# The depthwise 5x5 taps in two column phases, a split of x moved to VectorE and ScalarE, and column lines turned on ScalarE

### Which function is being tuned?

```python
def _mffn(x, in_w, dw3, dw5, out_w, fW):
    t = _conv1x1(x, in_w)
    x1, x2 = (t[:, :192], t[:, 192:])
    d1 = _dwconv(x1, dw3)                      # 192 channels, 3x3
    x_gate, x1_2 = (d1[:, :128], d1[:, 128:])
    x2 = _dwconv(x2, dw5)                      # 64 channels, 5x5
    y = jax.nn.gelu(x_gate, approximate=False) * jnp.concatenate([x1_2, x2], axis=1)
    y = _conv1x1(y, out_w)
    ...                                        # 8x8 patches: rfft2, times fW, irfft2
# layer 1
h = xe + _lin_attn(_ln(xe, rn_g, rn_b), row weights)
hc = _ln(h.swapaxes(1, 2), cn_g, cn_b)
h = h + _lin_attn(hc, column weights).swapaxes(1, 2)
f = _ln(h, fn_g, fn_b)
f = jax.nn.gelu(f @ w1.T + b1, approximate=False) @ w2.T + b2
return jnp.moveaxis(h + f, -1, 1)
```

### What does the change do?

In `conv_ffn` the 5x5 channels are kept in DRAM as 32 pairs, with even and odd columns apart. A window holds 3 channel pairs x 20 rows x 2 column phases on 120 partitions, and its outputs are 16 rows x 2 phases x 3 pairs on 96 partitions; each of the two halves of the window takes 3 matmuls of 128 columns. There are 11 such windows for two strips (66 matmuls of 128 columns, where there were 11 windows with 5 matmuls of 256 columns), and 10 windows with 3x3 taps (30 matmuls of 256 columns, where there were 9 windows and 27 matmuls). A round has 11 slots. ScalarE writes the expanded rows in phases, copies each window's result by itself (two went in one copy), and puts the phases of the results together once a strip (`mix`). The stores and loads of the 5x5 channels are in pieces of 520 and 512 bytes on one side. In `line_attention` for columns the copy of lines moves from GpSimd to ScalarE. In `ffn` the high part of x moves from VectorE to ScalarE and the low part from GpSimd to VectorE.

```diff
@@ -60,17 +62,16 @@
 def band_groups():
 
     at = 0
-    order = [("5", 0), ("5", 1), ("3", 0), ("3", 1), ("5", 2), ("5", 3), ("3", 2), ("3", 3), ("5", 4), ("5", 5),
-             ("5", 6), ("5", 7), ("3", 4), ("3", 5), ("5", 8), ("5", 9), ("3", 6), ("3", 7), ("both", 0), ("3", 8)]
-    for kind, n in order:
-        first, count, rows, taps = {"5": (68 + 6 * n, 6, 20, 5), "3": (7 * n, 7, 18, 3), "both": (63, 5, 20, 5)}[kind]
-        yield first, count, rows, at, taps
-        at += 2 * PATCH * count * taps
+    fives = [("5", 3 * n, min(3, 32 - 3 * n)) for n in range(11)]
+    threes = [("3", first, count) for first, count in zip((0, 7, 14, 21, 28, 34, 40, 46, 52, 58), (7,) * 4 + (6,) * 6)]
+    for kind, first, count in [g for pair in itertools.zip_longest(fives, threes) for g in pair if g]:
+        yield kind, first, count, at
+        at += 3 * 16 * count * (4 if kind == "5" else 1)
 
 
 STRIP_PAIRS = PATCH // 2
 BAND_GROUPS = list(band_groups())
-BAND_COLUMNS = max(at + 2 * PATCH * count * taps for _, count, _, at, taps in BAND_GROUPS)
+BAND_COLUMNS = max(at + 3 * 16 * count * (4 if kind == "5" else 1) for kind, _, count, at in BAND_GROUPS)
...
-    n_windows, n_slots, n_groups = HW2 // 16, 10, len(BAND_GROUPS)
-    AHEAD, TOE, NW, ND = 9, 3, 12, 5
-    zeros_sb = sb("zeros", [P, 2 * ZP])
+    n_windows, n_slots, n_groups = HW2 // 16, 11, len(BAND_GROUPS)
+    AHEAD, TOE, NW, ND = 7, 2, 9, 6
+    HP = ZP // 2
     bands_sb = sb("bands", [P, BAND_COLUMNS])
     zx_sb = sb("zx", [P, 2, TR, ZP])
     zy_sb = sb("zy", [P, 2, QR, ZP])
     t_sb = sb("t", [P, 2, 2, TR, ZP])
     acc_sb = sb("acc", [P, 2, 2, QR, W])
-    wide_sb = sb("wide", [P, 2, 2, QR, ZP])
+    wide_sb = sb("wide", [P, 2, SR, ZP])
     win_sb = sb("win", [P, NW, ZP])
-    made_sb = sb("made", [P, ND, 2, W])
+    made_sb = sb("made", [P, ND, W])
+    phased_sb = sb("phased", [P, SR, 2, HW2])
...
             def store_wide(s):
                 sp.wait_ge(s_tc, t_index["wide", s, 1] + 1)
-                at = 2 + SR * (s % per_image)
-                for q in range(2):
-                    sp.dma_start(padded(s // per_image)[:, at + q:at + q + SR - 1:2, :], wide_sb[:, s % 2, q, :, :]
+                b, at = s // per_image, 2 + SR * (s % per_image)
+                sp.dma_start(threes(t23, b)[:, ZP * at:ZP * (at + SR)],
+                             wide_sb[image(0), s % 2, :, :].rearrange("p r x -> p (r x)")).then_inc(wide_out.sem_of(s), 16)
+                for j in range(2):
+                    sp.dma_start(fives(t23, b).rearrange("c (r j x) -> c r j x", j=2, x=HP)[:, 2 * at:2 * (at + SR), j, :],
+                                 wide_sb[C + 32 * j:C + 32 * j + 32, s % 2, :, :].rearrange("p r (f x) -> p (r f) x", f=2)
                                  ).then_inc(wide_out.sem_of(s), 16)
...
             def load_window(n):
-                b, (first, count, rows, _, _) = n // n_groups, BAND_GROUPS[n % n_groups]
+                kind, first, count, _ = BAND_GROUPS[n % n_groups]
+                b, at = image_of(n), first_row(n)
                 if n % n_groups == 0:
-                    s = min(2 * b + 2, n_strips - 1)
+                    s = min(2 * (n // n_groups) + 2, n_strips - 1)
                     for k_last in range(max(s - 1, 0), s + 1):
                         sp.wait_ge(wide_out.sem_of(k_last), wide_out.count(k_last))
                 if n >= NW:
                     sp.wait_ge(s_toe, n - NW + 1)
-                at = 2 * SR * (b % bands_per_image) + (20 - rows) // 2
-                sp.dma_start(win_sb[0:count * rows, n % NW, :],
-                             padded(b // bands_per_image)[first:first + count, at:at + rows, :]
-                             ).then_inc(win_in.sem_of(n), 16)
-
-            def store_made(p):
-                sp.wait_ge(s_made, p + 1)
-                for j in range(2):
-                    b, (first, count, _, _, _) = (2 * p + j) // n_groups, BAND_GROUPS[(2 * p + j) % n_groups]
-                    at = 2 * SR * (b % bands_per_image)
-                    sp.dma_start(d23[b // bands_per_image].rearrange("c (r x) -> c r x", x=W)[
-                                     first:first + count, at:at + 2 * SR, :],
-                                 made_sb[0:2 * SR * count, p % ND, j, :]
-                                 ).then_inc(made_out.sem_of(p), 16)
+                if kind == "3":
+                    src = threes(t23, b).rearrange("c (r x) -> c r x", x=ZP)[first:first + count, at + 1:at + 19, :]
+                    sp.dma_start(win_sb[0:18 * count, n % NW, :], src).then_inc(win_in.sem_of(n), 16)
+                else:
+                    src = fives(t23, b).rearrange("c (r x) -> c r x", x=ZP)[first:first + count, 2 * at:2 * at + 40, :]
+                    sp.dma_start(win_sb[0:40 * count, n % NW, :], src).then_inc(win_in.sem_of(n), 16)
+
+            def store_made(n):
+                kind, first, count, _ = BAND_GROUPS[n % n_groups]
+                b, at = image_of(n), first_row(n)
+                sp.wait_ge(s_made, n + 1)
+                if kind == "3":
+                    to = threes(d23, b).rearrange("c (r x) -> c r x", x=W)[first:first + count, at:at + 16, :]
+                    sp.dma_start(to, made_sb[0:16 * count, n % ND, :]).then_inc(made_out.sem_of(n), 16)
+                else:
+                    to = fives(d23, b).rearrange("c (r x) -> c r x", x=W)[first:first + count, 2 * at:2 * at + 32, :]
+                    sp.dma_start(to, made_sb[0:32 * count, n % ND, :]).then_inc(made_out.sem_of(n), 16)
 
             def load_other(s):
-                for p in range(10 * (s // 2) + 10 - ND, 10 * (s // 2) + 10):
-                    sp.wait_ge(made_out.sem_of(p), made_out.count(p))
+                end = n_groups * (s // 2 + 1)
+                for n in range(end - ND, end):
+                    sp.wait_ge(made_out.sem_of(n), made_out.count(n))
                 if s >= 2:
                     sp.wait_ge(s_h, 2 * (s - 1))
+                if s >= 1:
+                    sp.wait_ge(s_mixed, s)
                 at = SR * W * (s % per_image)
-                sp.dma_start(other_sb[:, s % 2, :, :].rearrange("p r x -> p (r x)"),
-                             d23[s // per_image][:, at:at + SR * W]).then_inc(other_in.sem_of(s), 16)
+                sp.dma_start(other_sb[image(0), s % 2, :, :].rearrange("p r x -> p (r x)"),
+                             threes(d23, s // per_image)[:, at:at + SR * W]).then_inc(other_in.sem_of(s), 16)
+                for j in range(2):
+                    sp.dma_start(phased_sb[C + 32 * j:C + 32 * j + 32, :, :, :].rearrange("p r f x -> p (r f) x"),
+                                 fives(d23, s // per_image).rearrange("c (r j x) -> c r j x", j=2, x=HW2)[
+                                     :, 2 * SR * (s % per_image):2 * SR * (s % per_image + 1), j, :]
+                                 ).then_inc(other_in.sem_of(s), 16)
...
             def band(n):
-                _, count, rows, at, taps = BAND_GROUPS[n % n_groups]
-                p, j, size = n // 2, n % 2, 2 * SR * count
+                kind, _, count, at = BAND_GROUPS[n % n_groups]
+                size = (16 if kind == "3" else 32) * count
+                out, win = ps_toe[n % 2][0:size, :], win_sb[:, n % NW, :]
                 pe.wait_ge(win_in.sem_of(n), win_in.count(n))
-                if j == 0 and p >= 2:
-                    pe.wait_ge(s_made, p - 1)
-                for dx in range(taps):
-                    x = dx + (5 - taps) // 2
-                    last = pe.matmul(ps_toe[p % 2][0:size, W * j:W * j + W],
-                                     bands_sb[0:count * rows, at + size * dx:at + size * dx + size],
-                                     win_sb[0:count * rows, n % NW, x:x + W], start=(dx == 0), stop=(dx == taps - 1))
+                if n >= 2:
+                    pe.wait_ge(s_made, n - 1)
+                for j in range(1 if kind == "3" else 2):
+                    for e in range(3):
+                        matrix = slice(at + size * (3 * j + e), at + size * (3 * j + e + 1))
+                        if kind == "3":
+                            last = pe.matmul(out[:, 0:W], bands_sb[0:18 * count, matrix], win[0:18 * count, e + 1:e + 1 + W],
+                                             start=(e == 0), stop=(e == 2))
+                        else:
+                            last = pe.matmul(out[:, HW2 * j:HW2 * j + HW2], bands_sb[0:40 * count, matrix],
+                                             win[0:40 * count, HP * j + e:HP * j + e + HW2], start=(e == 0), stop=(e == 2))
                 last.then_inc(s_toe, 1)
...
                 for q in range(2):
-                    last = act.activation(wide_sb[:, s % 2, q, 2 * c:2 * c + 2, 2:2 + W],
-                                          ps_t[q][:, :].rearrange("p (r x) -> p r x", x=W), ACT.Copy)
+                    rows = wide_sb[:, s % 2, 4 * c + q:4 * c + q + 3:2, :]
```

(152 more changed lines are left out.)

19 lines of the change are left out of this document (10 added, 9 removed).

### What does the profiler show before the change?

One profiled execution on the slowest core, in us unless ns is written; L12 is line 12 of the kernel. 1 busy time (PEld: TensorE's weight loads), 2 busy tenths in 40 slices (PEclk: granted clock), 3 DMA queues, 4 the chain that ended last, 5 costly groups with the idle time before them and its releaser, 6 DMA issues. The chain is left out here.

```text
span 11068.6 us, 167308 instructions
## 1 busy us (share of the span) xinstructions
PE 10325.9 (93%) x57564; PEld 7042.7 (64%) x57564; DVE 7937.7 (72%) x10976; ACT 5548.0 (50%) x9047; POOL 3710.7 (34%) x3206
## 2 busy tenths in 40 slices
PE   8989998999998999999999999997999899888888
PEld 3339994346665666666666666665888788734444
DVE  7771215874442777777777777777888788889999
ACT  6770003667775444444444444443555455566776
POOL 5660000258885000000000000001333566578887
PEclk9999999999998999999999999998999999999999
DMA  5553233589998777777777777773443333277776
GB/s 168 171 160 80 76 78 103 160 219 308 310 314 276 209 212 210 210 213 213 208 212 213 211 210 210 212 209 117 142 149 138 122 138 138 117 194 202 201 200 187
DMA packets 1329065, 2052.62 MB, mean 185 GB/s; under 512 B 92144, under 2 KB 1068400, under 8 KB 1274736
## 3 DMA queue, kind: packets, MB, share of 16 engines
q1 hardware_dynamic: 1328240, 2041.93, 63.8%
HBM read 1194.79 MB, written 779.67 MB: 178 GB/s over the span
## 5 line engine op out<-in xcount | busy, mean ns | idle before, releaser
L1597 DVE SCALAR_TENSOR_TENSOR conv_ffn()_acc<-conv_ffn()_t,all_w,conv_ffn()_acc 128x1024 f32<-128x1024 f32 x2048 | 2509.7, 1276 | 125.4 <-ACT conv_ffn()_acc L1537 125.4
L1461 PE MATMUL psum<-conv_ffn()_win,conv_ffn()_bands 120*96 120x256 f32 (+1 forms) x10496 | 2493.7, 385 | 0.0
L1461 PEld LDWEIGHTS psum<-conv_ffn()_win,conv_ffn()_bands 120*96 120x96 f32 (+1 forms) x10496 | 1703.7, 167 | 805.7 <-issue 367.0
L1941 POOL TENSOR_TENSOR line_attention(row,)_sq<-line_attention(row,)_ct 128x512 f32<-128x512 f32 x256 | 265.9, 1039 | 4737.2 <-ACT line_attention(row,)_ct L1881 4736.3
L648 PE MATMUL psum<-conv_qk,gram()_g 128*128 128x128 f32 x6144 | 756.0, 280 | 10.4 <-DMA gram()_g<-scratch_glob 10.4
L2301 POOL TENSOR_TENSOR ffn()_lo<-ffn()_z,ffn()_stack 64x512 fp32r<-64x512 f32 x512 | 677.9, 1324 | 250.0 <-POOL ffn()_xlo L2293 204.6
L648 PEld LDWEIGHTS psum<-conv_qk,gram()_g 128*128 128x128 f32 x6144 | 707.4, 192 | 29.2 <-DMA gram()_g<-scratch_glob 12.0
L1546 ACT ACTIVATE conv_ffn()_made<-psum 96x512 f32<-96x512 f32 (+1 forms) x576 | 342.5, 595 | 734.4 <-PE psum L1461 733.6
L676 DVE COPY gram()_qk<-psum 128x512 f32<-128x512 f32 x256 | 176.9, 691 | 722.2 <-PE psum L648 722.2
L1029 POOL TENSOR_TENSOR local_branch(True,)_y<-local_branch(True,)_xg,local_branch(True,)_r 128x512 f32<-128x512 f32 x128 | 162.4, 1268 | 1401.7 <-DVE local_branch(True,)_r L998 1401.7
L1472 PE MATMUL psum<-all_w,conv_ffn()_h 128*128 128x64 f32 x4096 | 519.0, 282 | 116.8 <-DVE conv_ffn()_h L1607 113.6
(11 more groups left out here) (316 smaller groups left out, 23046.2 us busy)
## 6 DMA issues: line engine op xcount, KB each, us to landing
scratch_t<-conv_ffn()_wide SPq DMA_DIRECT2D x256, 520.0 KB, 5.7
conv_ffn()_other<-scratch_d SPq DMA_DIRECT2D x128, 1024.0 KB, 11.7
conv_ffn()_zx<-scratch_z SPq DMA_DIRECT2D x256, 325.0 KB, 6.3
conv_ffn()_win<-scratch_t SPq DMA_DIRECT2D x640, 121.9 KB
conv_ffn()_win<-scratch_t SPq DMA_DIRECT2D x576, 128.0 KB
scratch_z<-project_out()_z SPq DMA_DIRECT2D x128, 520.0 KB, 6.4
conv_ffn()_zy<-scratch_z SPq DMA_DIRECT2D x128, 520.0 KB, 8.6
gram()_g<-scratch_glob SPq DMA_DIRECT2D x256, 258.0 KB, 3.9
```

The lines of the kernel that those rows point to most:

```text
L1461: last = pe.matmul(ps_toe[p % 2][0:size, W * j:W * j + W], bands_sb[0:count * rows, at + size * dx:at + size * dx + size], win_sb[0:count ...
L1597: dve.scalar_tensor_tensor(acc, window(s, o, t), w("dw3")[:, t:t + 1], acc, ALU.mult, ALU.add).then_inc(s_tap, 1)
```

### What were the times without the change?

| | before |
|---|---|
| median of 3 runs | 11060.07 us |
| the profiled execution, own time | 11070.48 us |
| its span | 11068.6 us |
| TensorE (PE) busy | 10325.9 us (93%) |
| VectorE (DVE) busy | 7937.7 us (72%) |
| ScalarE (ACT) busy | 5548.0 us (50%) |
| GpSimd (POOL) busy | 3710.7 us (34%) |
| granted TensorE clock over the span | 0.98 |

### What was expected?

The prediction took TensorE as the limit in conv_ffn (334 of 340 us busy) and VectorE in ffn (1083 of 1100 us). Its sum was 11060 - 370 (conv_ffn) - 40 (column attention) - 30 (ffn) = 10620 us, range 10440 to 10870.

### Did it help?

Run time went up by 9.1%.

The changed kernel takes 12081.55 us (median of 4 runs, 12077.15 to 12086.22), the kernel before 11067.84 us in the same comparison: a ratio of 1.0913, with a 95% interval of 1.089 to 1.0935. It is slower by about 1014 us, far above the range.

What follows compares the result with a forecast made beforehand.

Steps and rivals of the forecast that it cites:

- reading the DMA engines' room off their mean share: In conv_ffn, DMA was taken to need 0.76 x 31.6 = 24 us a strip, leaving TensorE as the limit.
- The strongest way to slower: In conv_ffn, 512- and 520-byte pieces saturate DMA, adding 8 us; strip over 32 us, kernel about 11150 us; slower 0.06.
- The columns saved on TensorE: In conv_ffn, narrower passes at 0.138 us save 3.4 us a strip, 435 us in all, taken as 370.
- Column attention: Moving the line copies to ACT speeds VectorE's result from 642 towards 477 ns; TensorE then limits; about 40 us gained.
- ffn: In ffn, VectorE, the limit, swaps a cast for a dearer subtraction, GpSimd does a third less; 30 us gained, either sign possible.

### Why was the prediction wrong?

The kernel took 12081.55 us where 10620 had been forecast and 11067.84 were taken before. The main cause: the 5x5 windows have 3 channel pairs where they had 6 channels, and the kernel's loads and stores of them walk DRAM channel by channel, so each went over 3 of the 16 DMA engines in place of 6. The phase conv_ffn went from 4054 to 5204 us. Walking the same data row by row, with the band matrices permuted to match and the same data packets, issues and matmuls, brought it to 4055 us and the kernel from 12081.55 to 10902.93 us. The records then hold 14208 more packets of 4 bytes, exactly what transfers over 10 and 16 engines in place of 3 would leave if each has one such packet on every engine that it uses, and no data packet became quicker (58.6 ns before the reordering, 63.2 after it).

- **The step that failed: reading the DMA engines' room off their mean share.** The forecast was that TensorE stays the limit of a strip and its savings are collected. For that it took "0.76 x 31.6 = 24 us a strip" as what DMA needs, so that only 8 us of extra packet time could make it the limit. That is a mean over 16 engines. The first engine had 35.4 us of packet time in a strip of 31.7 us before the change, and 49.2 us after it, if narrow transfers take the same first engines each time; no run shows which engines they take. The mean share fell to 0.64 while the strip grew to 40.7 us. A falling share was a sign of the trouble.
- **The strongest way to slower was named at the right place, for the wrong reason and at a tenth of the size.** It was the DMA engines, but by the pieces of 512 and 520 bytes, at 11150 us. Those pieces are all there in the reordered kernel that takes 10902.93 us. The diff showed the real reason in the shape of the windows, 3 pairs x 40 rows, and the prediction counted packets only.
- **The columns saved on TensorE: right in price, not collected.** The forecast was 0.138 us for a pass of 128 columns and 3.4 us saved a strip (its 14.7 us for 60 wide passes is 14.5 at its own price of 0.242, which makes 3.5). With the transfers of all windows row-first the passes cost 0.135 us (292.6 us for 2169 of them) and 0.258 us (253.8 us for 984 wide ones), so that two strips take 132 x 0.135 + 60 x 0.258 = 33.3 us for 39.7 us, 3.2 us a strip. In that kernel conv_ffn is 156 us shorter than before, not 370: a strip takes 30.45 us with TensorE busy for 28.6 of them, and what holds it there is open. The whole kernel then takes 10758.45 us, inside the range of the forecast, though made up otherwise: less from conv_ffn and more from ffn. In the kernel as changed the saving was worth nothing, because TensorE was no longer the limit.
- **TensorE's clock fell with the waits.** As TensorE waited, its granted clock in conv_ffn fell from 0.99 to 0.83 (between its levels of 2.4 and 1.2 GHz), and it was busy for 33.2 us a strip (2039.56 of 2500 us, x 40.7) where 28.7 us were enough at 0.95. The clock follows the waits: it was back at 0.95 once the reordering had shortened them. Nor was it the limit: in a run with 12 slots for ScalarE's copies of window results in place of 6, TensorE was busy for 8% less time and the kernel took as long.
- **ScalarE's waits pointed at the wrong thing.** ScalarE waited half the time for a store to free one of the slots for window results. Twelve slots in place of six gave 12069.31 us: the wait moved to a load. Six windows in place of ten in the kernel before cost nothing (11076.93 us). Stores issued by ScalarE gave 261 us of the 1014 that were lost.
- **Column attention: 28 us gained for a forecast of 40, by another way.** The forecast said that VectorE's result, 642 ns for columns against 477 ns for rows, was slowed by GpSimd's copies. With the copies gone it takes 647 ns, so they weren't what slowed it. Other operations did get shorter: the scaling of the keys went from 1019 to 305 ns and the step before it (the kernel function of keys and queries) from 1046 to 438 ns. Both read two tiles of SBUF, where the result reads PSUM and one tile. That they gave the 28 us wasn't tested.
- **ffn: 130 us gained for a forecast of 30.** VectorE gave up a cast of 640 ns and took a subtraction of 1103 ns, which is dearer as forecast. But its multiplication fell from 1721 to 938 ns and the two casts of z from 898 to 433 ns each, in the kernel in which GpSimd does only the low part of z. No run changed GpSimd's work alone. In all VectorE's four groups went from 1352 to 1032 us, and TensorE became the limit (1095.5 of 1100 us busy). The relief was mis-sized: the prediction let it pay for little more than the subtraction. The Trainium skill, in SBUF — State Buffer, section "SBUF: two separate sides", says that VectorE and GpSimd share a pair of ports that only one of them holds at a time. The trace agrees in direction for the multiplication, with its 1721 and 938 ns.

### What carries over to other kernels?

Before a window or tile is made of fewer channels, look at the outermost dimension of each transfer on both sides: the same rows over 3 DMA engines in place of 6 turned a stage of 4054 us into one of 5204 us at a lower mean DMA share, and a reordering that the arithmetic can absorb (here a permutation of the matrices' rows and columns) undoes it. A mean share of the DMA engines is no measure of their room, and neither is the largest wait a name for the limit: lengthen the ring, and see whether the time moves or only the wait does.

### What did the runs show that had not been expected?

- The kernel before was at the edge too: the same reordering took 64 us off it (11070.24 to 11005.85 us), although TensorE was busy for 2449 of 2500 us. Before it, there was no moment of the stretch with fewer than 2 packets under way; after it, there are 9% of such time, the thin end of the stage included.
- SyncE's DMA instructions filled 388 of 400 us before the change and 387 of 400 us after it, for about 32 and 36 transfers a strip. In the changed kernel 351 transfers filled them; with the 5x5 windows row-first 461 took 377 us, and the kernel before with its windows row-first made 410 in 317 us. Their length follows how fast the transfers drain, so a full issuing engine was no evidence that issuing is the limit.
- Stores issued by ScalarE in place of SyncE, still over 3 engines, took a strip from 40.7 to 38.6 us. Whether that is the shorter line on SyncE or a second queue that lets packets of two transfers mix on the leading engines was not told apart.
